# Token list by one-hot products, expert tiles written out, and the maxima of second attention two steps later

## What was changed

The list of tokens is made as a product: for each column of 128 tokens VectorE marks the row of every token's slot (`in_row`), GpSimd marks its tile with the token's number (`in_tile`), and TensorE sums 64 such products in one PSUM bank. The expert tiles are written out, 67 in place of 68, without rounds. In `second_attention` the maxima start four steps into a group instead of two.

```diff
-UNROLL = 17
-TILES = -(-(B * TT + EXPERTS - 1) // UNROLL) * UNROLL
+TILES = B * TT + EXPERTS - 1
+NO_TOKEN = B * T
+BATCH = 8
...
     for g in range(1, GROUPS):
-        beside += maxima(g, q, NSTEP * (g - 1) + 2)
+        beside += maxima(g, q, NSTEP * (g - 1) + 4)
...
-                sp.wait_ge(scattered, 16 * NT)
-                sp.dma_start(tokens[:], table.rearrange("(p t) o -> p (t o)", p=P)).then_inc(tokens_in, 16)
-                sp.wait_ge(tokens_in, 16)
+                sp.wait_ge(zero_landed, 16)
...
+                for t in range(NT):
+                    if t % BATCH == 0:
+                        pe.wait_ge(rows_marked, t // BATCH + 1)
+                        pe.wait_ge(tiles_marked, t // BATCH + 1)
+                    last = nc.tensor.matmul(y_ps[0][:, 0:TILES], in_row[:, t, :], in_tile[:, t, :],
+                                            start=t == 0, stop=t == NT - 1)
+                last.then_inc(listed, 1)
...
-                nc.vector.scalar_tensor_tensor(out=place[:], in0=slot_lo[:], scalar=float(TILES), in1=slot_hi[:],
-                                               op0=ALU.mult, op1=ALU.add).then_inc(placed, 1)
+                nc.vector.tensor_copy(tile_of[:], slot_hi[:]).then_inc(tiles_known, 1)
+                link(nc.vector.tensor_copy(row_of[:], slot_lo[:]))
+                for t in range(NT):
+                    ins = nc.vector.tensor_scalar(in_row[:, t, :], count_sb[:], row_of[:, t:t + 1], None, ALU.is_equal)
+                    if t % BATCH == BATCH - 1:
+                        ins.then_inc(rows_marked, 1)
...
+                dve.wait_ge(listed, 1)
+                nc.vector.tensor_scalar(tokens[:], y_ps[0][:, 0:TILES], float(NO_TOKEN), None,
+                                        ALU.add).then_inc(tokens_ready, 1)
+                dve.wait_ge(tokens_ready, 1)
...
-                    pool.indirect_dma_start(table, bass.IndirectOffsetOnAxis(ap=place[:, t:t + 1], axis=0),
-                                            token_ids_sb[:, t:t + 1], None).then_inc(scattered, 16)
+                    ins = nc.gpsimd.tensor_scalar(in_tile[:, t, :], count_sb[:, 0:TILES], tile_of[:, t:t + 1],
+                                                  token_ids_sb[:, t:t + 1], ALU.is_equal, ALU.mult)
+                    if t % BATCH == BATCH - 1:
+                        ins.then_inc(tiles_marked, 1)
...
-        with nc.Fori(0, TILES // UNROLL, 1) as r:
-            with nc.Block() as block:
+        with nc.Block() as block:
...
-                    for k in range(UNROLL + 1):
-                        if k < UNROLL:
-                            experts[k] = pe.value_load(tile_expert[0:1, bass.ds(r * UNROLL + k, 1)], min_val=0,
+                for k in range(TILES + 1):
+                    if k < TILES:
+                        experts[k] = pe.value_load(tile_expert[0:1, k:k + 1], min_val=0,
...
-            for s in in_loop:
-                nc.sync.sem_clear(s)
-            nc.all_engine_barrier()
```

More of the change, by code:

```diff
@@ L291, in build @@
 def build(nc, x, wqkv, wout, bout, norms, wq, wdkv, wuk, wuv, wo, lnp, gate, gate_b, w1, b1, w2, b2,
-          cos, sin, perm, ident_f, ident_b, mask_b, before, starts, tile_ids, token_ids, no_token, zero_row, out):
+          cos, sin, perm, ident_f, ident_b, mask_b, before, starts, count, token_ids, zero_row, out):
     rows = nc.dram_tensor("rows", (B * T + 1, 2 * D), F32, kind="Internal").ap()
@@ L298, in build @@
                     cos, sin, perm, ident_f, ident_b, mask_b, rows, chosen)
-    build_experts(nc, rows, chosen, norms, w1, b1, w2, b2, ident_f, before, starts, tile_ids, token_ids, no_token,
-                  zero_row, out)
+    build_experts(nc, rows, chosen, norms, w1, b1, w2, b2, ident_f, before, starts, count, token_ids, zero_row, out)
 def build_sequences(nc, x, wqkv, wout, bout, norms, wq, wdkv, wuk, wuv, wo, lnp, gate, gate_b,
@@ L1131, in build_sequences, with build_experts @@
         run(*items_of_all())
-def build_experts(nc, rows, chosen, norms, w1, b1, w2, b2, ident_f, before, starts, tile_ids, token_ids, no_token,
-                  zero_row, out):
-    table = nc.dram_tensor("token_of_slot", (P * TILES, 1), U32, kind="Internal").ap()
+def build_experts(nc, rows, chosen, norms, w1, b1, w2, b2, ident_f, before, starts, count, token_ids, zero_row,
+                  out):
     out_rows = out.rearrange("b t d -> (b t) d")
@@ L1162, in build_experts @@
         starts_sb = sb("starts_sb", [P, NT])
-        tile_ids_sb = sb("tile_ids_sb", [P, TILES])
-        token_ids_sb = sb("token_ids_sb", [P, NT], U32)
+        count_sb = sb("count_sb", [P, P])
+        token_ids_sb = sb("token_ids_sb", [P, NT])
         oh = sb("oh", [P, NT, EXPERTS])
@@ L1175, in build_experts @@
         slot_hi = sb("slot_hi", [P, NT], I32)
-        place = sb("place", [P, NT], U32)
+        row_of = sb("row_of", [P, NT])
+        tile_of = sb("tile_of", [P, NT])
+        in_row = sb("in_row", [P, NT, P])
+        in_tile = sb("in_tile", [P, NT, TILES])
         tile_expert_f = sb("tile_expert_f", [P, TILES])
@@ L1179, in build_experts @@
         tokens = sb("tokens", [P, TILES], U32)
-        out_tokens = sb("out_tokens", [P, TILES], U32)
-        now = sb("now", [P, UNROLL], U32)
-        now_out = sb("now_out", [P, UNROLL], U32)
         xg = sb("xg", [P, GATHERED, 2 * D])
@@ L1190, in build_experts @@
         w_landed = sem("w_landed")
-        table_cleared = sem("table_cleared")
+        zero_landed = sem("zero_landed")
         ranked = sem("ranked")
         d_step = sem("d_step")
-        placed = sem("placed")
-        scattered = sem("scattered")
-        tokens_in = sem("tokens_in")
+        tiles_known = sem("tiles_known")
+        rows_marked = sem("rows_marked")
+        tiles_marked = sem("tiles_marked")
+        listed = sem("listed")
+        tokens_ready = sem("tokens_ready")
         experts_ready = sem("experts_ready")
-        now_ready = sem("now_ready")
         gathered = [sem(f"gathered{i}") for i in range(GATHERED)]
@@ L1211, in build_experts @@
         consts = [(norms_sb, norms), (idf, ident_f), (before_sb, before), (starts_sb, starts),
-                  (tile_ids_sb, tile_ids), (token_ids_sb, token_ids)]
+                  (count_sb, count), (token_ids_sb, token_ids)]
         with nc.Block() as block:
@@ L1219, in _ @@
                              chosen.rearrange("b p t e -> p b t e")).then_inc(s_const, 16)
-                sp.dma_start(table.rearrange("(p t) o -> p (t o)", p=P), no_token).then_inc(table_cleared, 16)
-                sp.dma_start(rows[B * T:], zero_row).then_inc(table_cleared, 16)
+                sp.dma_start(rows[NO_TOKEN:], zero_row).then_inc(zero_landed, 16)
                 for e in range(EXPERTS):
@@ L1281, in _ @@
                 link(nc.vector.tensor_copy(slot_i[:], slot_f[:]))
+                nc.vector.tensor_scalar(slot_hi[:], slot_i[:], P.bit_length() - 1, None, ALU.logical_shift_right)
                 link(nc.vector.tensor_scalar(slot_lo[:], slot_i[:], P - 1, None, ALU.bitwise_and))
-                link(nc.vector.tensor_scalar(slot_hi[:], slot_i[:], P.bit_length() - 1, None, ALU.logical_shift_right))
-                nc.vector.scalar_tensor_tensor(out=place[:], in0=slot_lo[:], scalar=float(TILES), in1=slot_hi[:],
-                                               op0=ALU.mult, op1=ALU.add).then_inc(placed, 1)
@@ L1287, in _ @@
-                link(nc.vector.tensor_scalar(tile_expert_f[:], tile_ids_sb[:], ends[:, 0:1], None, ALU.is_ge))
+                nc.vector.tensor_copy(tile_of[:], slot_hi[:]).then_inc(tiles_known, 1)
[4 more added lines that the diff above has]
+                        ins.then_inc(rows_marked, 1)
@@ L1288, in _ @@
+                link(nc.vector.tensor_scalar(tile_expert_f[:], count_sb[:, 0:TILES], ends[:, 0:1], None, ALU.is_ge))
                 for e in range(1, EXPERTS - 1):
-                    link(nc.vector.scalar_tensor_tensor(out=tile_expert_f[:], in0=tile_ids_sb[:], scalar=ends[:, e:e + 1],
-                                                        in1=tile_expert_f[:], op0=ALU.is_ge, op1=ALU.add))
+                    link(nc.vector.scalar_tensor_tensor(out=tile_expert_f[:], in0=count_sb[:, 0:TILES],
+                                                        scalar=ends[:, e:e + 1], in1=tile_expert_f[:],
+                                                        op0=ALU.is_ge, op1=ALU.add))
@@ L1291, in _ @@
                 nc.vector.tensor_copy(tile_expert[:], tile_expert_f[:]).then_inc(experts_ready, 1)
                 dve.wait_ge(experts_ready, 1)
-                dve.wait_ge(tokens_in, 16)
-                link(nc.vector.tensor_scalar(out_tokens[:], tokens[:], 0.0, None, ALU.add))
+                dve.wait_ge(listed, 1)
+                nc.vector.tensor_scalar(tokens[:], y_ps[0][:, 0:TILES], float(NO_TOKEN), None,
+                                        ALU.add).then_inc(tokens_ready, 1)
+                dve.wait_ge(tokens_ready, 1)
@@ L1297, in _ @@
             @block.gpsimd
```

(206 more changed lines are left out.)

## What the kernel has to compute

```python
attn_num = jnp.exp(jnp.einsum('bhqd,bhkd->bhqk', q_rot, k_rot) / scale)
attn_den = jnp.sum(jnp.exp(jnp.einsum('bhqd,bhkd->bhqk', q, k) / scale), axis=-1, keepdims=True)
attn = jnp.where(causal == 0, 0.0, attn_num / attn_den)
...
scores = jnp.where(causal, jnp.einsum('bhqd,bhkd->bhqk', q, k) / np.sqrt(HEAD_DIM), -jnp.inf)
attn = jax.nn.softmax(scores, axis=-1)
...
top = jnp.argmax(x @ gate_w.T + gate_b, axis=-1)
onehot = jax.nn.one_hot(top, N_EXPERTS, dtype=x.dtype)
h = jax.nn.relu(jnp.einsum('btd,ehd->bteh', x, W1) + b1)
y = jnp.einsum('bteh,edh->bted', h, W2) + b2
return jnp.einsum('bted,bte->btd', y, onehot)
```

## Baseline

| what | value |
|---|---|
| time, median of 3 runs | 4553.45 us (4544.89 to 4557.05) |
| the profiled execution's own time | 4560.83 us |
| its span | 4559.0 us |
| TensorE busy | 3661.8 us (80%) |
| VectorE, ScalarE, GpSimd busy | 2159.1, 2384.0, 397.1 us |
| granted TensorE clock, 3840 to 3940 us | 0.50 of full speed |
| transfers, 3860 to 3870 and 3870 to 3880 us | 413 and 17 GB/s |
| 24 reductions of maxima in a group, mean | 955 ns each |
| GpSimd copy of 128 x 17 | 200 ns |
| GpSimd product of 128 x 1024 | 2444 ns |

### Profiler output for the unedited kernel

One profiled execution on the slowest core, in us unless ns is written; L12 is line 12 of the kernel. 1 busy time (PEld: TensorE's weight loads), 2 busy tenths in 40 slices (PEclk: granted clock), 3 DMA queues, 4 the chain that ended last, 5 costly groups with the idle time before them and its releaser, 6 DMA issues. The chain is left out here.

```text
span 4559.0 us, 57265 instructions
## 1 busy us (share of the span) xinstructions
PE 3661.8 (80%) x21548; PEld 1735.9 (38%) x21549; DVE 2159.1 (47%) x3645; ACT 2384.0 (52%) x3645; POOL 397.1 (9%) x286
## 2 busy tenths in 40 slices
PE   4878878888888788887887888788876574389889
PEld 1223333333333333333433333333333232266556
DVE  5432566356536653665366535653554652022222
ACT  1879744874487458745874587458742042011111
POOL 1000000000000000000000000000000001522222
PEclk8999999999899999999999999999998697699999
DMA  5434224422442244224412541244121213011111
GB/s 124 96 81 82 60 48 107 97 57 49 109 98 54 51 108 97 53 53 107 105 44 59 110 98 43 63 107 96 43 42 38 56 29 120 22 47 43 40 41 39
DMA packets 187122, 321.03 MB, mean 70 GB/s; under 512 B 30222, under 2 KB 64143, under 8 KB 185632
## 3 DMA queue, kind: packets, MB, share of 16 engines
q1 hardware_dynamic: 176128, 291.47, 28.9%
q0 software_dynamic: 10752, 26.26, 1.9%
HBM read 216.03 MB, written 102.17 MB: 70 GB/s over the span
## 5 line engine op out<-in xcount | busy, mean ns | idle before, releaser
L842 ACT ACTIVATE prob<-slot 128x1024 f32<-128x1024 f32 (+2 forms) x1280 | 1183.9, 939 | 1240.3 <-PE slot L742 772.5
L853 ACT ACTIVATE slot<-slot 128x1024 f32<-128x1024 f32 x1024 | 1045.9, 1022 | 79.4 <-PE slot L750 79.4
L738 PE MATMUL slot<-turned 99*128 99x512 bf16 (+6 forms) x3072 | 795.2, 335 | 198.4 <-DVE maxes L1092 59.6
L1092 DVE TENSOR_REDUCE maxes<-slot 128x1 f32<-128x768 f32 (+7 forms) x768 | 704.2, 955 | 322.9 <-PE slot L767 319.6
L750 PE MATMUL slot<-plain 96*128 96x512 bf16 x2048 | 615.7, 392 | 128.1 <-ACT slot L853 71.5
L782 PE MATMUL o_bank<-prob,vs 128*17 128x512 f32 (+3 forms) x6144 | 677.8, 515 | 21.6 <-ACT o_sb L864 11.1
L764 PE MATMUL slot<-turned 96*128 96x512 bf16 (+3 forms) x1536 | 424.0, 356 | 211.6 <-DMA turned<-head_parts 134.7
L738 PEld LDWEIGHTS slot<-turned 96*128 96x128 bf16 (+1 forms) x3072 | 278.7, 100 | 647.9 <-issue 160.5
L742 PE MATMUL slot<-mask_sb,idb 128*128 128x128 bf16 x2048 | 399.6, 223 | 0.0
L884 POOL TENSOR_TENSOR tmp<-tmp,table_sb 128x1024 f32<-128x1024 f32 x64 | 156.4, 2444 | 2411.0 <-ACT tmp L825 1397.8
L764 PEld LDWEIGHTS slot<-turned 96*128 96x128 bf16 x1536 | 132.1, 104 | 500.2 <-DVE maxes L1092 160.5
(11 more groups left out here) (143 smaller groups left out, 3407.2 us busy)
## 6 DMA issues: line engine op xcount, KB each, us to landing
head_parts<-parts SPq DMA_DIRECT2D x288, 256.0 KB
turned<-head_parts SPq DMA_DIRECT2D x448, 128.0 KB, 8.3
plain<-head_parts SPq DMA_DIRECT2D x224, 128.0 KB, 6.7
turned<-head_parts SPq DMA_DIRECT2D x64, 384.0 KB, 6.2
turned<-head_parts SPq DMA_DIRECT2D x64, 256.0 KB, 6.8
plain<-head_parts SPq DMA_DIRECT2D x32, 384.0 KB, 4.5
xs<-in_x SPq DMA_DIRECT2D x10, 1024.0 KB, 16.1
plain<-head_parts SPq DMA_DIRECT2D x32, 256.0 KB, 5.3
```

Of the source, the lines that this page charges most:

```text
L738: last = nc.tensor.matmul(dst, head(turned, g % 2, 1, j, rows_)[:, kb * P:(kb + 1) * P], head(turned, g % 2, 0, j, rows_)[:, lo:lo + w], s ...
L842: nc.scalar.activation(dst.rearrange("p (h n) -> p h n", h=heads)[:, :, 0:w], slot[:].rearrange("p (h n) -> p h n", h=heads)[:, :, 0:w], A ...
L853: nc.scalar.activation(slot[:], slot[:], ACT.Exp, scale=SCALE, accum_out=sums[:, qb, h:h + 1]).then_inc(drained(item), 1)
L1092: nc.vector.reduce_max(maxes[:].rearrange("p (j t) -> p j t", t=TT)[:, j:j + heads, qb], slot[:].rearrange("p (h n) -> p h n", h=heads)[:, ...
```

## A guess before measuring

The prediction placed the changes on the path that sets the end: list after the slots, loop of tiles, and TensorE's waits in second attention. 4553 - 58 - 64 - 35 = 4396 us, range 4345 to 4440.

## Measured

The edit saved 2.9% of the run time.

| | before | after |
|---|---|---|
| time, median | 4555.25 us (4544.89 to 4560.45, 4 runs) | 4428.68 us (4425.09 to 4431.44, 4 runs) |
| ratio, with its 95% interval | | 0.9706 (0.969 to 0.9722) |
| profiled execution, time and span | 4560.83 and 4559.0 us | 4429.14 and 4427.3 us |

The kernel is 126.6 us faster by the medians, 131.7 us by the two spans. Two events cut each span into the three parts that the change touches: the sum on VectorE that gives every token its slot (`slot_f`), and TensorE's first transpose of a tile (`x_ps`).

A forecast was written before the change was run, and what follows sets the result against it.

The forecast's parts named there:

- the three terms: The predicted savings: 58 us in making the token list, 64 us in the tiles, 35 us from later maxima in second attention.
- The loop: First tile to end: writing out 67 tiles without stops between rounds takes 544 us instead of 608, saving 64 us.
- cold start: At the start of the written out tiles: some 3 us added to 67 x 7.98 + 6.7 us.
- The list: From known slots to first tile: compares and small products take about 33 us instead of 91.2, saving 58 us.
- the estimate of 0.35 us for a GpSimd mark: In making the token list: each GpSimd compare of 67 columns takes 0.35 us, so 64 take 22 us.
- The maxima: In second attention: starting maxima two steps later wins some 75 us, gives back 40 us, and saves 35 us.
- two waits: TensorE's waits in second attention: stacked heads at a group's start, some 75 us less; row of maxima, 40 us given back.
- The way to a slower kernel: All 24 groups wait 6.1 us for the row of maxima, stacked-heads waits stay, list saves nothing: 4635 us; slower's chance 0.02.
- The weights cost nothing: While the token list is made: weight transfers add no time, having gone quiet by 3872 us.

## Looking back

### Why the prediction was right, and 33 us off in its sum

The forecast was 4396 us in 4345 to 4440; the kernel took 4428.7. **The main cause of the measured gain is that the rounds are gone, 67 us, and next that the scatters are gone, 41 us**: with the rounds put back alone the tiles take 614 us again instead of 547, and with the scatters put back alone the list takes 92 us instead of 51. The later maxima bring the least: with them put back alone the sequences were 17 us longer, and 23 us in the pair of traces before and after. 67 + 41 + 23 is the 131.7 us between those two spans; the medians lie 126.6 us apart. Of the miss of 33 us, 25 are in the three terms, 5 lie between the spans and the medians, and 2 are the median of the kernel before, which moved from 4553 to 4555 us with a fourth run.

- **The loop: 64 us forecast, 67 measured.** The step was to keep the pitch of a tile and the last round's 6.7 us of fill and drain, and to let everything else between rounds vanish. The pitch stayed at 7.98 us. Up to the issue of the last store, where the forecast counts to, the tiles take 543.1 us, and 544 were forecast; of the 3 us allowed for a cold start 1.7 were needed. What a round's end costs was then measured by cutting the written out tiles into four blocks without any loop: 53.6 us for three meetings. Most of the price is in stopping: the last stores land, the gathers start again, and TensorE, idle for about 11 us, comes back at a granted clock of 0.50 (5.48 us for a first layer that takes 3.44 otherwise). The loop's own instructions are some 5.6 us, and the 68th tile 8.0.
- **The list: 58 us forecast, 41 measured. This is the first term that was mis-sized.** The 92 us before are mostly GpSimd issuing 64 scatters, 80.7 us; the change puts 64 marks on GpSimd in their place. The step that failed was the estimate of 0.35 us for a GpSimd mark of 67 columns, drawn on a line between a copy of 17 columns (0.20 us) and a product of 1024 (2.44 us). A mark is another operation, a compare and a multiply with a scalar per partition each, and took 0.58 us with VectorE idle and 0.75 us while VectorE marked and the weights came in; 64 of them took 40.6 us instead of 22. That the marks were the limit, and not the products, was shown by moving them to VectorE: the list fell from 51.0 to 37.8 us. On VectorE a pair of marks took 0.42 us, and 0.20 of that is the mark of rows (12.7 us for 64), so the same mark costs about 0.22 us there. The Trainium skill, GPSIMD Engine Reference, section 4.1 Engine selection, says that operations with one tensor input run on GpSimd at roughly line rate. The trace does not agree for this form: 0.58 us against 0.22.
- **The maxima: 35 us forecast, 17 to 23 measured. This is the second.** It was foreseen as two waits, about 75 us won at the start of a group and 40 us lost at its end. The two were nearly right: 82.4 us less for the stacked heads, 42.7 us more for the row of maxima. For the second that is partly luck, as the 40 us were taken without a working. What the sum left out is a third wait: TensorE waited 18 us longer for VectorE's maxima. That they now run beside other steps of the group is the likely reason, but was not tried. With the maxima started six steps into a group all this shows large: the wait for the row of maxima is 118 us, the waits for VectorE's maxima rise by a further 38, and the sequences are 112.5 us longer than with four, which gives back nearly all that the change had won. Of the remaining 45 us of that loss, 39 are smaller waits for ScalarE and VectorE.
- **The way to a slower kernel**, waits for the row of maxima in all 24 groups, did not come with the change, which starts the maxima four steps in: TensorE waited 13 times for the row, 48.8 us together. Started six steps into a group, it nearly came, with 22 waits and 118 us.
- The weights cost nothing, as forecast: in the written out kernel the first tile waits for its gather and not for them.

### What to carry to other kernels

A loop whose rounds end in a meeting costs a drained pipeline each time, 17.9 us here, and the trace has the price: the distance between two rounds less the tiles at their steady pitch. Before an engine is given work of a new form, take its cost from a row of that form and not from a line between other operations; here an error of 0.28 us a mark was 18 us over 64. When a transfer is awaited at the start of a stage and its result at the end, moving the stage trades one wait for the other: price both, and the engine in between as well.

### What was not expected of the hardware

In the kernel with all marks on VectorE, TensorE ran 64 products in 27.58 us without a gap, and its granted clock stayed at 0.50 of full speed (1.2 of 2.4 GHz) throughout. It rose during the first layer of the first tile. Busy time by stretch of that kernel:

```profile
core 0: us, PE busy (x) PEld busy (x) DVE busy (x) ACT busy (x) POOL busy (x), PEclk, DMA share, GB/s
3849.30:3860.00 10.70, 10.70 (x50) 10.70 (x51) 10.70 (x52) 0.00 (x0) 0.00 (x0) 0.50 1.00 419
3860.00:3877.00 17.00, 16.86 (x80) 16.67 (x79) 13.71 (x66) 0.00 (x0) 0.00 (x0) 0.50 0.08 33
...
3884.00:3887.00 3.00, 3.00 (x6) 1.28 (x6) 0.00 (x0) 0.62 (x2) 0.00 (x0) 0.60 0.34 107
3887.00:3892.00 5.00, 3.57 (x17) 1.99 (x16) 1.56 (x2) 0.67 (x1) 0.00 (x0) 1.00 0.00 0
```

In the first two lines the weight load engine is busy for as long as TensorE, in the two after them for about half as long (1.28 of 3.00 us and 1.99 of 3.57). The Trainium skill, TensorE: Matmul & The Clock Gate, Part 1, says that the low clock is the default and that activity releases it; these products were busy in the profile and did not. What it is about them was not tried.
